# Recurrent gated mixture of experts on one core: later pair counts for scatters and gathers, another order in the head, the last unit tile by tile

## What was changed

- The first segment is routed in three groups of four tiles, no longer in eight and four. VectorE takes the statistics and scales of the batches 2 and 3 earlier, makes the gates' weights and the ratios in another place, and the low part of the shared weights before the block counts. ScalarE makes the normalised values of batch 2 ahead of the first scores, and loads the Silu table at the start. The first weights load stands ahead of the fill of `x_slots`.
- The head's scatters of the tiles 1, 2 and 3 wait for steps of the shared expert, and the tiles from 4 on for a gate one later than before.
- The scatters of segment 1 start at pair count 11 and spread over 17 (before 7 and 18); those of segment 2 at 28 over 14 (before 25 and 12).
- The gathers of the units 0 to 11 and the units' combines go by later pair counts.
- The last unit is gathered, combined, multiplied, added and stored tile by tile.

```diff
-GROUP_TILES = (8, 4, 8, 4, 8)
+GROUP_TILES = (4, 4, 4, 8, 4, 8)
...
-    SCATTER_PAIR = (0, 7, 25)
-    SCATTER_PAIRS = (0, 18, 12)
+    SCATTER_PAIR = (0, 11, 28)
+    SCATTER_PAIRS = (0, 17, 14)
     PIECES = 8
-    GATE_LEAD = 3
+    GATE_LEAD = 2
...
-        UNIT_PAIR = (41, 45, 49, 53, 57, 61, 71, 75, 78, 82, 85)
-        GATHER_PAIR = (37, 41, 45, 49, 53, 57, 67, 70, 73, 77, 80, 83)
+        UNIT_PAIR = (46, 50, 55, 59, 64, 68, 74, 77, 80, 83)
+        GATHER_PAIR = (43, 47, 52, 56, 61, 65, 70, 73, 76, 79, 82, 85)
         GATHER_PAIRS = (4, 3)
...
+        def tile_order(c):
+
+            if c < NU - 1:
+                return [(k, j) for k in range(TOPK) for j in range(FT)]
+            return [(k, j) for j in range(FT) for k in range(TOPK)]
+
...
+            load_weights(0)
+            eng.wait_ge(zeroed, 1)
+            fill(0)
             eng.wait_ge(zeroed, 5)
-            fill(0)
...
-            for n in range(STAGES):
+            for n in range(1, STAGES):
                 load_weights(n)
...
-            store_out(NU - 1)
-            eng.wait_ge(stored, 16 * NU)
+            for j in range(FT):
+                n = (NU - 1) * FT + j
+                eng.wait_ge(summed, NU + j)
+                eng.dma_start(o_view[:, n, :], mix_sb[:, n, :]).then_inc(stored, 16)
+            eng.wait_ge(stored, 16 * (NU - 1 + FT))
...
+            def beside_gates(n):
+
+                if n == 1:
+                    eng.wait_ge(sh_silu_done, 1)
+                elif n == 2:
+                    eng.wait_ge(sh_hidden, 1)
+                elif n == 3:
+                    eng.wait_ge(sh_lo, 1)
+                elif n > 3:
+                    eng.wait_ge(gate_pre, n - GATE_LEAD)
+
...
-                    if s == 0 and n > GATE_LEAD:
-                        eng.wait_ge(gate_pre, n - GATE_LEAD)
+                    if s == 0:
+                        beside_gates(n)
...
-            norm_ratio(0)
+            norm_stats(2)
             state_weights()
-            gate_bias_rows()
-            norm_stats(2)
             norm_stats(3)
             x_low(0)
+            norm_scale(1)
             x_transposed(0)
             x_low(1)
+            choose_scores(0)
             x_transposed(1)
-            norm_scale(1)
-            choose_scores(0)
+            x_low(2)
             choose_largest(0)
-            x_low(2)
             choose_index(0)
             choose_marks(0)
-            norm_ratio(1)
             choose(1)
+            choose(2)
+            gate_bias_rows()
+            weights_low(0)
             block_counts(0)
             block_starts(0)
-            route_slots(0)
-            route_rows(0)
-            route_slots(1)
-            route_rows(1)
+            for g in SEG_GROUPS[0]:
+                route_slots(g)
+                route_rows(g)
             blocks_ended(0)
+            norm_ratio(0)
+            norm_ratio(1)
             block_experts(0)
             gate_weights()
             state_bias_sum()
-            weights_low(0)
...
+            for k in range(TOPK):
+                combine_last(0, k)
+            multiply(LAST - 1)
+            add_x(LAST - 1)
+            for k in range(TOPK - 1):
+                combine_last(1, k)
+            multiply_last(0)
+            add_x_last(0)
+            combine_last(1, TOPK - 1)
+            multiply_last(1)
+            add_x_last(1)
...
+            eng.wait_ge(ones_set, 1)
+            eng.activation(silu_first[:, :], ones_col[:, :], ACT.Silu)
...
             x_transposed(0)
+            x_transposed(1)
+            x_norm_values(2)
             route_batch(0)
-            x_transposed(1)
+            x_high(2)
             route_batch(1)
-            x_norm(2)
```

More of the change, by code:

```diff
@@ L187, in recurrent_gated_moe @@
         outw_f, outw_c, outw_rows = sb("outw_f", [P, D]), sb("outw_c", [P, D], f16), sb("outw_rows", [P, D], f16)
+        silu_first = sb("silu_first", [P, 1])
         start = [sb(f"start{i}", [P, C]) for i in range(2)]
@@ L254, in recurrent_gated_moe @@
         y_in = [[sem(f"y_in{i}_{k}") for k in range(TOPK)] for i in range(FIN_RING)]
+        y_last = sem("y_last")
         xf_in = [sem(f"x_fin_in{i}") for i in range(XF_RING)]
@@ L514, in gather_y @@
                     eng.wait_ge(product, c - FIN_RING + 1)
[L515 to L524, removed]
+                for k, j in tile_order(c):
+                    n = c * FT + j
+                    if c < len(GATHER_PAIR):
+                        i = k * FT + j
+                        eng.wait_ge(pair_t, GATHER_PAIR[c] + i * GATHER_PAIRS[s] // (TOPK * FT))
+                    eng.indirect_dma_start(
+                        out=fin_y[:, r, j, k, :], out_offset=None, in_=y_slots[s],
+                        in_offset=bass.IndirectOffsetOnAxis(ap=slot_u[:, n * TOPK + k:n * TOPK + k + 1], axis=0))\
+                        .then_inc(y_last if c == NU - 1 and j == 0 else y_in[r][k], 16)
             for s in range(NSEG):
@@ L541, in transposed, with x_transpose_part @@
                 t.then_inc(signal, 1)
-            def x_transpose(b):
[L544 to L549, removed]
+            def x_transpose_part(b, part):
+                s, made, taken = b % XN_RING, (x_hi, x_lo)[part], (xT_hi, xT_lo)[part]
+                eng.wait_ge(made, b + 1)
+                if b:
+                    eng.wait_ge(taken, b)
+                transposed(part, lambda j: xn_parts[:, s, j % BT, part, (j // BT) * P:(j // BT + 1) * P], 2 * BT, x_t)
+            def x_transpose(b):
+                x_transpose_part(b, 0)
+                x_transpose_part(b, 1)
             def route_batch(b):
@@ L649, in _ @@
             x_transpose(0)
+            x_transpose_part(1, 0)
             eng.wait_ge(router_split, 2)
@@ L652, in _ @@
             route_batch(0)
-            x_transpose(1)
+            x_transpose_part(1, 1)
             route_batch(1)
-            bias_products()
-            eng.wait_ge(before_set, 1)
             x_transpose(2)
             route_batch(2)
-            rank(0)
-            rank(1)
+            eng.wait_ge(before_set, 1)
+            for g in SEG_GROUPS[0]:
+                rank(g)
             eng.wait_ge(tri_set, 2)
@@ L663, in _ @@
             block_starts(0)
+            bias_products()
             blocks_ended(0)
@@ L820, in beside @@
                 if slot == 10:
-                    rank(2)
+                    rank(3)
                 if slot == 14:
-                    rank(3)
+                    rank(4)
                     block_counts(1)
@@ L829, in beside @@
                 if slot == 38:
-                    rank(4)
+                    rank(5)
                     block_counts(2)
@@ L1297, in combine, with combine_last, multiply_last, add_x_last @@
                                              op1=ALU.add).then_inc(combined, 1)
+            LAST = NU - 1
+            def combine_last(j, k):
+                r, n, acc = LAST % FIN_RING, LAST * FT + j, fin_sum[:, LAST % FIN_RING, j, :]
+                if j == 0 and k == 0:
+                    eng.wait_ge(y_last, 16 * TOPK)
+                    eng.wait_ge(sh_down, LAST + 1)
+                if j:
+                    eng.wait_ge(y_in[r][k], 16 * (FT * (LAST // FIN_RING) + 1))
+                if k:
+                    eng.wait_ge(combined, TOPK * (FT * LAST + j) + k)
+                eng.scalar_tensor_tensor(out=acc, in0=fin_y[:, r, j, k, :], scalar=topk_w[:, n, k:k + 1],
+                                         in1=acc if k else SP[1][:, j * D:(j + 1) * D], op0=ALU.mult,
+                                         op1=ALU.add).then_inc(combined, 1)
+            def multiply_last(j):
+                tile = mix_sb[:, LAST * FT + j, :]
+                eng.wait_ge(silu_done, LAST + 1 + j)
+                eng.wait_ge(mix_done, NU)
+                eng.tensor_tensor(tile, fin_sum[:, LAST % FIN_RING, j, :], tile, ALU.mult).then_inc(product, 1)
+            def add_x_last(j):
+                tile = mix_sb[:, LAST * FT + j, :]
+                eng.wait_ge(product, LAST + 1 + j)
+                eng.wait_ge(xf_in[LAST % XF_RING], 16 * (LAST // XF_RING + 1))
+                eng.tensor_tensor(tile, tile, x_fin[:, LAST % XF_RING, j, :], ALU.add).then_inc(summed, 1)
             def multiply(c):
@@ L1315, in beside @@
                     out_bias()
-                for g, first in ((2, 3), (3, 7), (4, 27)):
+                for g, first in ((3, 3), (4, 7), (5, 27)):
                     if slot == first:
                         choose_scores(g)
-                    if slot == first + (1 if g < 4 else 3):
+                    if slot == first + (1 if g < 5 else 3):
                         choose_largest(g)
-                    if slot == first + (3 if g < 4 else 6):
+                    if slot == first + (3 if g < 5 else 6):
                         choose_index(g)
-                    if slot == first + (4 if g < 4 else 9):
+                    if slot == first + (4 if g < 5 else 9):
```

(22 more changed lines are left out.)

## What the kernel has to compute

```python
def attn(x):                                     # x is the normalised input
    xn = layernorm(x) * ln_w + ln_b
    u = xn @ Ws.T + bs + xn @ Wi.T + bi
    H = scan(lambda h, u_t: tanh(h @ A.T + u_t))  # along the sequence of 2048
    return (H @ Wo.T + bo) * sigmoid(xn @ Wg.T + bg) + x

def ffn(xt):                                     # 4096 x 256
    scores = sigmoid(xt @ gate_w.T)              # 16 experts
    _, idx = top_k(scores + gate_b, 4)
    w = take(scores, idx); w = 2.5 * w / sum(w)
    y = sum over experts e: comb[:, e] * ((silu(xt @ w1_e.T) * (xt @ w3_e.T)) @ w2_e.T)
    return y + (silu(xt @ w1_s.T) * (xt @ w3_s.T)) @ w2_s.T

xn = layernorm(x)
out = x + attn(xn) * silu(ffn(xn))
```

## The kernel as it stood

| what | value |
|---|---|
| median of 3 runs | 560.62 us (559.27 to 569.72) |
| profiled execution: its own time, its span | 564.42 us, 562.4 us |
| PE, DVE, ACT, POOL busy | 382.3, 306.3, 283.8, 263.4 us |
| mean granted clock of PE | 0.863 of full speed |
| bytes moved by DMA | 127.06 MB, mean 226 GB/s |
| scatters, gathers on GpSimd | 128 of mean 1021 ns, 128 of mean 982 ns |

### Profiler output for the unedited kernel

How to read it: one execution, slowest core, us unless ns; L and a number is a source line. 1 busy time by engine, 2 the same in 40 slices (tenths; PEclk the granted TensorE clock), 3 DMA queues, 4 the chain that set the end, 5 groups by cost and what they waited for, 6 DMA issues and landing times.

```text
span 562.4 us, 11496 instructions
## 1 busy us (share of the span) xinstructions
PE 382.3 (68%) x3631; PEld 302.1 (54%) x3631; DVE 306.3 (54%) x901; ACT 283.8 (50%) x531; POOL 263.4 (47%) x280
## 2 busy tenths in 40 slices
PE   0535457797985788697768989999954876775110
PEld 0423235465884677575556767778843765662000
DVE  4768556467750345632543588887611644383454
ACT  1571546677751455564555767777733654361000
POOL 2007757650017355565664656561065445503773
PEclk9999758889996699998997999999985988885555
DMA  7987839953765578668776899998664776534454
GB/s 248 386 269 242 292 114 327 341 172 123 247 224 195 173 241 292 215 194 267 243 240 201 265 303 267 346 301 254 209 190 143 222 242 205 174 121 140 140 147 124
DMA packets 106553, 127.06 MB, mean 226 GB/s; under 512 B 10241, under 2 KB 95874, under 8 KB 106498
## 3 DMA queue, kind: packets, MB, share of 16 engines
q1 hardware_dynamic: 92528, 92.17, 51.0%
q0 software_dynamic: 12288, 33.57, 18.8%
q10 hardware_dynamic: 1682, 0.59, 0.4%
HBM read 59.71 MB, written 66.58 MB: 225 GB/s over the span
## 4 chain that ended last, share of the span: by engine, by line
PE 30%; another core or an unknown queue 12%; issue 11%; DVE 11%; ACT 6%; POOL 5%; DMA 1%; ACTq 0%; POOLq 0%; DVEq 0%
PE bank L712 11%; PE bank L735 7%; POOL xn_parts L521 5%; PE bank L540 5%; PE bank L725 3%; DVE xn_parts L1295 3%; ACT xn_f L1515 2%; DVE xn_f L1244 2%; DVE sh_h L1250 1%; DVE sh_silu L1258 1%; ACT xn_f L1523 1%; PE bank L759 1%; DVE mix_sb L1272 1%; PE bank L764 1%
## 5 line engine op out<-in xcount | busy, mean ns | idle before, releaser
L499 POOL DMA_INDIRECT x_slots<-xn_parts,slot_u x128 | 130.6, 1021 | 159.7 <-DVE slot_e L993 45.3
L521 POOL DMA_INDIRECT xn_parts<-y_slots,slot_u x128 | 125.7, 982 | 131.3 <-DMA y_slots<-y_ring 48.9
L712 PE MATMUL bank<-w_all,xn_f 128*128 x1038 | 139.4, 285 | 14.1 <-issue 8.8
L1244 DVE SCALAR_TENSOR_TENSOR xn_f<-bank,xn_f 128x256 f32<-128x256 f32 x88 | 36.9, 420 | 167.3 <-ACT xn_f L1523 116.2
L712 PEld LDWEIGHTS bank<-w_all,xn_f 128*128 128x128 f16 x1038 | 101.8, 103 | 37.0 <-issue 22.4
L1515 ACT ACTIVATE xn_f<-bank 128x1024 f16<-128x1024 f16 x88 | 88.5, 1006 | 33.3 <-remote 20.4
L1539 ACT ACTIVATE y_ring<-bank 128x512 f32<-128x512 f32 x88 | 51.9, 590 | 79.2 <-remote 40.0
L735 PE MATMUL bank<-w_all,sh_silu 128*128 x519 | 79.0, 291 | 18.0 <-issue 9.0
L735 PEld LDWEIGHTS bank<-w_all,sh_silu 128*128 128x128 f16 x519 | 49.1, 105 | 28.5 <-issue 20.7
L540 PE MATMUL bank<-ident_h,w_stage 128*128 128x128 f16 x692 | 57.5, 228 | 4.1 <-issue 2.8
L1523 ACT ACTIVATE xn_f<-bank 128x256 f32<-128x256 f32 x88 | 33.4, 380 | 42.0 <-remote 22.5
(11 more groups left out here) (168 smaller groups left out, 469.7 us busy)
## 6 DMA issues: line engine op xcount, KB each, us to landing
w_stage<-x_slots SPq DMA_DIRECT2D x85, 256.0 KB
y_slots<-y_ring SPq DMA_DIRECT2D x85, 256.0 KB
x_ring<-in_x SPq DMA_DIRECT2D x32, 256.0 KB
x_slots<-zero_h SPq DMA_DIRECT2D x1, 8064.0 KB, 31.8
x_slots<-zero_h SPq DMA_DIRECT2D x7, 1024.0 KB
x_slots<-zero_h SPq DMA_DIRECT2D x7, 768.0 KB
w_stage<-in_w13t SPq DMA_DIRECT2D x17, 256.0 KB
x_ring<-in_x SPq DMA_DIRECT2D x8, 512.0 KB, 7.6
```

The costliest lines, as they stand in the source:

```text
L499: eng.indirect_dma_start(out=x_slots[s], out_offset=bass.IndirectOffsetOnAxis(ap=slot_u[:, n * TOPK + k:n * TOPK + k + 1], axis=0), in_=xn ...
L521: eng.indirect_dma_start(out=fin_y[:, r, j, k, :], out_offset=None, in_=y_slots[s], in_offset=bass.IndirectOffsetOnAxis(ap=slot_u[:, n * T ...
L712: mm = eng.matmul(gu[:, j * 2 * F:(j + 1) * 2 * F], xg_T[:, n % 2, ((j * 2 + px) * KD + k) * P:((j * 2 + px) * KD + k + 1) * P], w_all[:, ...
L1244: eng.scalar_tensor_tensor(out=h_sb[:, n % 2, 0:nb, :], in0=gv[:, 0:nb, F:2 * F], scalar=DESCALE, in1=silu_sb[:, n % 2, 0:nb, :], op0=ALU. ...
```

## Expected

Pairs are two thirds of the time, slowed by GpSimd's indirect DMAs; the tail is bound by 32 gathers. Sum 12 + 3.5 + 1 takes 560.6 to about 544 to 545 us; it says 545, range 532 to 558.

## Measured

New time over old: 0.9589, so faster.

| | before | after |
|---|---|---|
| median, runs on the same chip | 564.39 us (559.27 to 569.72, 4 runs) | 537.12 us (535.63 to 537.79, 4 runs) |
| ratio after / before, 95% interval | | 0.9589 (0.9546 to 0.9632) |
| span of the profiled execution | 562.4 us | 535.6 us |

The change makes the kernel 4.1% faster, some 23 us.

The account below looks back on a forecast made before the run.

Parts of the forecast that it names:

- two large terms: Pair stage, about 12 us from ending both bursts, and head, 3 to 4 us from earlier scale and low weights.
- the small one: Tail: the last tile's shorter combine, silu, multiply and add save about 1 us.
- two bursts of indirect DMAs: Thirteen at 170 to 190 us, fifteen at 410 to 430 us, only two pairs passing in each; later counts remove both.
- The strongest way to no gain: Indirect DMAs cost the same anywhere; spreading only moves it: about 556 us, 563 with a late last unit; same 0.30.
- The pair stage: Expert pairs: two pairs at 4 to 5 us regained, twice, some 18 us, less a third: about 12 us.
- The head: Before the pairs: third batch's scale sooner, low weights earlier, table load of 1.28 us before the silu: 3 to 4 us.
- pacing the head's scatters later adds nothing: In the head: later scatters gain nothing, as the pairs start well after the last of them.
- The tail: Stays bound by 32 gathers behind the last store; only the last tile's shorter steps save about 1 us.

## Review

### Why the prediction was right, and which of its sizes were off

The forecast was a gain of 16.5 us, from 12 in the pairs, 3.5 in the head and 1 in the tail; the measured gain is some 23 us. The mechanism held, its two large terms were too small, and the small one did not come.

**The main cause: two bursts of indirect DMAs.** The forecast said that the kernel before lost time where GpSimd issued scatters or gathers back to back beside the expert pairs, since the pair counts meant to pace them had already gone by, and that later counts would end that. This is the main cause of the measured gain. The two bursts of the kernel before begin where GpSimd had waited past the counts, for the slots of the second segment and for the landing of a store:

```profile
165.75 1.00 POOL L499 DMA_INDIRECT x_slots<-xn_parts,slot_u  x1 [45.34 <-DVE slot_e L993]
...
409.21 0.94 POOL L521 DMA_INDIRECT xn_parts<-y_slots,slot_u  x1 [26.34 <-DMA y_slots<-y_ring]
```

With the new counts alone in the kernel before the time fell from 566.46 to 547.57 us, a ratio of 0.962, against 0.959 for the whole change. With the old counts put back in the kernel after, both bursts were back and the ratio was 0.978 (552.93 us). And with seventeen scatters of the kernel after held back and let go at once, some eight pairs later than the old burst, it was 0.981 (555.74 us): the cost went with the burst, not with its place. The parts do not add up exactly: 3.8% for the counts alone and 2.2% for the rest alone are more than the 4.1% of both, and the intervals are too wide to tell whether that is more than chance.

**The price of one indirect DMA depends on its neighbours.** The strongest way to no gain was that a DMA costs the same wherever it lies. It does not. The pairs 8 to 12 took 15.66 us with none beside them (where the scatters were held back), 18.78 us with seven paced ones and 32.23 us with sixteen in a burst: (18.78 - 15.66) / 7 = 0.45 us each when paced, (32.23 - 15.66) / 16 = 1.04 us each in the burst. Nor is it the number of DMAs in a stretch. The kernel before let seven pairs pass at 310 to 330 us beside fourteen paced ones, where two passed at 170 to 190 us beside thirteen back to back. Windows of the pair activation, then of GpSimd:

```profile
310.00:330.00 20.00, 6.54 (x7) 1.00 0.92 283
```

```profile
310.00:330.00 20.00, 12.42 (x14) 1.00 0.92 283
```

The part of the rival that is true was in the forecast too: what leaves a burst is paid for elsewhere. The pairs 72 to 87 went from 65.1 us with 32 gathers to 72.2 us with 40. Not all of it need be the eight gathers: with the scatters' counts alone changed, that stretch took 70.5 us with 32.

**The pair stage was sized too low.** The forecast put 12 us on it: two pairs at 4 to 5 us for each bad stretch, 18 us, less a third for what moves. The two bad stretches gave back 22.7 us, and what moved took 5.7 us of it, so the term that was too small is the price of a burst. Altogether the two profiled executions show 17.0 us from the first pair to the last (13.45 at the pairs 8 to 12, 9.28 at 68 to 72, 7.1 lost at 72 to 87, and 1.3 in between), and 3.3 us more from the last pair to the first gather of the third segment, a term that the sum did not have. In all kernels with the new gather and unit counts that step was 13.0 to 14.1 us, in those with the old ones 15.6 to 16.3 us, so it belongs to them; by what way was not tried.

**The head was sized too low.** The forecast was 3 to 4 us, from the routing chain, the low weights and the table load. It measured 7.2 us at the first pair, 130.02 against 137.26 us, and these are two gains that stand one behind the other. The routing ended sooner (the last small product of the routing at 41.02 us against 44.47), and behind it the shared expert's first product no longer waits for the low part of its weights (in the kernel before VectorE made it from 47.68 us on, in 0.95 us, and the product began at 48.78 us). With those weights put back behind the gates' weights the product began at 45.61 us and not at 41.32, and the first pair came 4.2 us later. The table load counted for nothing: in the kernel before it stood at 39.44 us, and the silu behind it began at 51.53 us, 2.75 us behind the start of that product (2.77 us in the kernel after, with no table load before it). The whole runs could not resolve these 4 us (ratios of 0.958 and 0.959, with intervals that overlap); the traces do, as the first pair stood at 129.9 to 130.3 us in the three kernels that have the whole new head.

**That pacing the head's scatters later adds nothing agrees with the trace.** The last of them started at 114.3 us (115.2 before), the first pair at 130.0. No run changed this alone.

**The tail did not win its 1 us.** The forecast was about 1 us from the last unit done tile by tile. Behind the last gather's issue it won 0.75 us (7.52 against 8.27 us), but from the first to the last of the 32 gathers the kernel took 41.7 us against 40.3. With the new gather counts it was 40.7 to 42.3 us, with the old ones 40.2 to 40.4. From the first gather to the end the tail is 0.7 us longer. The timeline of the kernel after shows the shorter last steps, one tile of 256 and not two:

```profile
528.08 1.32 POOL L544 DMA_INDIRECT xn_parts<-y_slots,slot_u  x1 [0.30 <-issue]
...
531.59 0.48 DVE L1338 SCALAR_TENSOR_TENSOR xn_parts<-xn_parts,topk_w 128x256 f32<-128x256 f32 x1
...
532.10 0.42 ACT L1668 ACTIVATE xn_parts<-xn_parts 128x256 f32<-128x256 f32 x1 [3.67 <-issue]
532.55 0.43 DVE L1346 TENSOR_TENSOR mix_sb<-xn_parts,mix_sb 128x256 f32<-128x256 f32 x1 [0.48 <-ACT xn_parts L1668]
533.01 0.42 DVE L1352 TENSOR_TENSOR mix_sb<-mix_sb,x_ring 128x256 f32<-128x256 f32 x1
```

The last combine starts 2.2 us after the last gather's issue ended (528.08 + 1.32 = 529.40 us), right behind VectorE's own work for the other tile. The Trainium skill, Perfetto Trace Analysis, section DMA Instruction — SWDGE (GPSIMD), says that the profile's end of such an instruction is when its last descriptor is written, not when the data has moved. The trace agrees: the queue of the scatters and gathers still moved 0.13 MB, the size of one gather, from 529.4 us on (packets, MB, share of 16 engines' time up to 531.7 us).

```profile
q0 software_dynamic: 48, 0.13, 23.5%
```

**The counts have to be moved together.** The scatters' counts alone gave a ratio of only 0.9955: their burst was gone, but they now ended at pair 41, past the count at which the gathers were to begin, and eighteen gathers went out within the pairs 40 to 44, which took 29.7 us in place of 12.0. The gathers' counts alone gave 0.9874. If the two simply multiplied, that would make 0.983; together they gave 0.962.

### What to carry to other kernels

A pace given by a count holds only where the work is released ahead of that count: where it is released later (slots not yet known, a queue not yet done, stores not yet landed), the backlog goes out back to back, and here that cost the pairs more than twice what the same DMAs cost when spread (1.04 against 0.45 us each). So read for each stage the real time of release, set the first count at or behind it, and move the counts of the stages behind on the same in-order queue as well. And look at pairs per stretch beside the DMAs per stretch: in this case a stretch where GpSimd was busy, the DMA engines were half idle and hardly a pair passed was such a backlog each time.

### What the runs showed of the hardware that was not expected

In a burst it is not the bandwidth that runs out. The DMA queues of the kernel before at 410 to 430 us (packets, MB, share of 16 engines' time), then of the same kernel at 390 to 410 us, then of the kernel after at 170 to 190 us with thirteen paced scatters:

```profile
q0 software_dynamic: 672, 1.84, 30.4%
q1 hardware_dynamic: 1075, 1.03, 16.6%
```

```profile
q1 hardware_dynamic: 4447, 4.28, 70.2%
```

```profile
q1 hardware_dynamic: 3730, 3.66, 59.5%
q0 software_dynamic: 620, 1.70, 23.4%
```

A packet of the hardware queue took 0.166 x 16 x 20 us / 1075 = 49 ns in the window of the burst, 51 ns in the quiet stretch and 51 ns beside paced scatters. But these 1075 packets all lie before or behind the stand. In the stand itself, at 416.5 to 429 us of the kernel before, one queue alone moved data:

```profile
q0 software_dynamic: 443, 1.20, 33.2%
```

No direct transfer was held up there: from 429 us to the end q1 moved 13.90 MB, and the direct transfers issued from then on are 54 with 13.89 MB, so nothing was outstanding. The kernel with the held-back scatters shows the same in its burst, with no packet of q1 at 204 to 217 us. The Trainium skill, DMA: Bandwidth & Descriptors, section SWDGE vs HWDGE vs iDMA, says that a DMA engine goes round robin between the queues of the two kinds. Sharing of that kind would show as direct traffic that waits at busy engines. In the stand there was none to wait and the engines' share was 0.33, so the sharing is not what makes the engines stand.

The engines keep going through the first four to seven DMAs of a burst, and then stand: PE stood or slowed behind the fourth of the gathers at 409 us and of the held-back scatters, and behind the seventh of the scatters at 165.75 us. The timeline of the kernel before, where its gathers had begun at 409.21 us:

```profile
415.46 0.95 POOL L521 DMA_INDIRECT xn_parts<-y_slots,slot_u  x1 [0.30 <-issue]
415.67 0.10 PEld L712 LDWEIGHTS bank<-w_all,xn_f 128*128 128x128 f16 x1 [0.61 <-issue]
416.38 0.38 PE L712 MATMUL bank<-w_all,xn_f 128*128 x2 [1.06 <-issue]
...
416.71 0.95 POOL L521 DMA_INDIRECT xn_parts<-y_slots,slot_u  x1 [0.30 <-issue]
417.09 0.10 PEld L712 LDWEIGHTS bank<-w_all,xn_f 128*128 128x128 f16 x1 [0.61 <-issue]
417.82 0.49 PE L712 MATMUL bank<-w_all,xn_f 128*128 x3 [1.07 <-issue]
...
429.20 0.60 ACT L1539 ACTIVATE y_ring<-bank 128x512 f32<-128x512 f32 x1 [8.56 <-remote]
```

PE gets two or three matmuls done per gather and then none, though it waits for nothing that the profile shows, and ScalarE stands for 8.56 us. As PE stands, its granted clock falls from 2.4 to 1.2 GHz: 1.00 up to 418 us, and 0.50 in each three-microsecond stretch from 421 to 433 us, so that the pair behind the burst is slow as well (its twelve matmuls of L712 took 2.77 us at 432 us, 1.47 us at 410 us). What the engines wait for in a burst (instructions, the updates of their semaphores or something else) the traces don't tell, and it wasn't tried.
